# The drain of a mixture and attention stage, written out batch by batch

## The edit

The seven steps of the drain are taken out of `steps`. In their place each engine gets a list of calls, one function per operation and batch, in an order of its own. Each batch of the drain has a PSUM bank of its own (`late_bank`), and buffers of its own in the memory of the mixture's weights, which are dead by then. The second norms are taken for two batches in one instruction on GpSimd (`second_root`). ScalarE takes over the shifts of both norms, the bias of the exponential, the negated maximum of the logits, the shares (`rows_weighed`) and the places (`rows_placed`); the first two and the last two came from GpSimd and VectorE. SyncE loads the context and mask of the last two batches ahead of the last eight steps into memory of their own. Both scatters of a batch are calls of their own, each with the three waits. Outside the drain nothing else changes (an empty function in the first stage goes).

```diff
@@ middle_phase
+    FIRST = B - GB
...
+    def late_bank(b):
+        return (5, 6, 4, 2, 0, 1, 3)[b - FIRST + 3]
...
-        for u in range(LAG_SEND):
-            step(turns, u, (False, u < LAG_ATT, u < LAG_OUT, u < LAG_ROUTE, True))
@@ SyncE
-            for t in range(1, turns):
+            for t in range(1, turns - 1):
...
+            for n in range(2):
+                b = B - 2 + n
+                sp.dma_start(ctx_late[:, n, :, :], ...).then_inc(m["weights_in"], 16)
+                sp.dma_start(mask_late[:, n, :], ...).then_inc(m["weights_in"], 16)
+            for u in range(TURN - 2):
+                load(turns - 1, u)
+                store(turns - 1, u - 3)
...
+            store(turns - 1, TURN - 5)
+            late_rows(B - 2)
+            store(turns - 1, TURN - 4)
+            late_rows(B - 1)
+            store(turns - 1, TURN - 3)
+            late_weights(B - 2)
+            late_weights(B - 1)
...
@@ GpSimd
+            def second_root(b):
+                n = b - FIRST
+                pool.wait_ge(m["ag2"], b + 2)
+                nc.gpsimd.tensor_scalar(var_late[:, n:n + 2, :], mv_late[:, n:n + 2, 1:2], EPS, None, ALU.add).then_inc(m["eps2"], 1)
+                pool.wait_ge(m["eps2"], FIRST + n // 2 + 1)
+                nc.gpsimd.tensor_tensor(rstd_late[:, n:n + 2, :], var_late[:, n:n + 2, :], half[:]..., ALU.pow).then_inc(m["rs2"], 1)
...
+            def scatter_to(b, n):
+                pool.wait_ge(m["slots_rdy"], b + 1)
+                pool.wait_ge(m["comb_rdy"], b + 1)
+                pool.wait_ge(m["token_rdy"], b + 1)
+                nc.gpsimd.indirect_dma_start(dram["dispatch"], ...).then_inc(scattered[b % ROW_SLOTS], 16)
...
+            token(B - 6)
+            scatter1(B - 8)
+            scatter2(B - 8)
+            third_root(B - 6)
+            second_root(B - 4)
+            low_weights(B - 4)
+            low_weights(B - 3)
+            second_root(B - 2)
+            token(B - 5)
+            token(B - 4)
+            third_root(B - 5)
+            count_rows(B - 7)
+            scatter1(B - 7)
+            scatter2(B - 7)
+            third_root(B - 4)
+            count_rows(B - 6)
+            scatter1(B - 6)
+            third_root(B - 3)
+            scatter2(B - 6)
+            token(B - 3)
+            third_root(B - 2)
+            count_rows(B - 5)
...
+            token(B - 1)
+            count_rows(B - 1)
+            scatter1(B - 2)
+            scatter2(B - 2)
+            scatter1(B - 1)
+            scatter2(B - 1)
+            low_weights(B - 2)
+            low_weights(B - 1)
+            pool.wait_ge(m["w_lo_rdy"], B)
@@ TensorE
+            mixture_turned(B - 4)
+            mixture_turned(B - 3)
+            mixture_turned(B - 2)
+            mixture_turned(B - 1)
+            probs_turned(B - 5)
+            rows_turned(B - 6)
+            values(B - 5)
+            norm_turned(B - 4)
+            route(B - 6)
+            norm_turned(B - 3)
+            scores(B - 4)
+            scores(B - 3)
+            rank(B - 7)
...
@@ ScalarE
+            def exponent(b):
+                act.wait_ge(m["masked_rdy"], b + 1)
+                nc.scalar.activation(bias_late[...], max_late[...], ACT.Copy, scale=-float(D) ** -0.5).then_inc(m["eb_rdy"], 1)
+                act.wait_ge(m["eb_rdy"], b + 1)
+                nc.scalar.activation(late_probs(b), late_probs(b), ACT.Exp, bias=bias_late[...], ...).then_inc(m["exp_rdy"], 1)
...
+            def rows_weighed(b):
+                act.wait_ge(m["sumw_rdy"], b + 1)
+                nc.scalar.activation(rows[:, b % ROW_SLOTS, AT_W:AT_W + E], unscaled[:], ACT.Copy, scale=first_w[:]).then_inc(m["comb_rdy"], 1)
...
+            def high_weights(b):
+                act.wait_ge(m[f"w_in{b % 2}"], of_two(b))
+                nc.scalar.activation(w_hi[...], w_raw[:, b % 2, :], ACT.Copy).then_inc(m["w_hi_rdy"], 1)
...
+            high_weights(B - 4)
+            high_weights(B - 3)
+            third_mean(B - 6)
+            exponent(B - 5)
+            third_rows(B - 6)
+            probs_copied(B - 5)
+            second_shift(B - 4)
...
+            exponent(B - 4)
+            norm_copied(B - 2)
+            exponent(B - 3)
+            probs_copied(B - 4)
+            rows_placed(B - 7)
+            rows_weighed(B - 7)
...
@@ VectorE
...
+            def chosen_of(b):
+                dve.wait_ge(m["which_rdy"], 2 * b + 2)
+                dve.wait_ge(m["cum_rdy"], b)
...
+            masked_scores(B - 4)
+            masked_scores(B - 3)
+            picks(B - 7)
...
```

More of the change, by code:

```diff
@@ new lines, in scores @@
+            def scores(b):
+                pe.wait_ge(m["x2nT_rdy"], b + 1)
+                if b < B - 2:
+                    pe.wait_ge(ctxT_in[b % 2], of_two(b))
+                    keys = ctxT[:, b % 2, :, :]
+                else:
+                    pe.wait_ge(m["weights_in"], 16 * (N_W + 4))
+                    keys = ctx_late[:, b % 2, :, :]
+                for kc in range(DC):
+                    last = nc.tensor.matmul(psum[0:S, late_bank(b), 0:KV], x2nT_late[:, b - FIRST, kc, :], keys[:, kc, :], start=(kc == 0), stop=(kc == DC - 1))
+                last.then_inc(m["s1_done"], 1)
@@ new lines, in probs_turned, with values @@
+            def probs_turned(b):
+                pe.wait_ge(m["exp_rdy"], b + 1)
+                for c in range(NKC):
+                    last = nc.tensor.transpose(psum[0:KC, late_bank(b), c * S:(c + 1) * S], late_probs(b)[:, c * KC:(c + 1) * KC], ident[0:S, 0:S])
+                last.then_inc(m["pT_done"], 1)
+            def values(b):
+                pe.wait_ge(rows_in[b % 2], of_two(b))
+                pe.wait_ge(m["pT_rdy"], b + 1)
+                for c in range(NKC):
+                    last = nc.tensor.matmul(psum[0:S, late_bank(b), 0:D], late_probsT(b)[:, c, :], ctx_rows[:, b % 2, c, :], start=(c == 0), stop=(c == NKC - 1))
+                last.then_inc(m["o_done"], 1)
@@ new lines, in rows_turned, with route @@
+            def rows_turned(b):
+                pe.wait_ge(m["x3n_rdy"], b + 1)
+                for kc in range(DC):
+                    last = nc.tensor.transpose(psum[:, late_bank(b), kc * S:(kc + 1) * S], rows[:, b % ROW_SLOTS, kc * 128:(kc + 1) * 128], ident[0:S, 0:S])
+                last.then_inc(m["x3nT_done"], 1)
+            def route(b):
+                pe.wait_ge(m["x3lo_rdy"], b + 1)
+                n = 0
+                for left, right in ((xT_hi, route_whi), (xT_hi, route_wlo), (xT_lo, route_whi)):
+                    for kc in range(DC):
+                        last = nc.tensor.matmul(psum[0:S, late_bank(b), DC * S:DC * S + E], left[:, kc, b * S:(b + 1) * S], right[:, kc, :], start=(n == 0), stop=(n == 5))
+                        n += 1
+                last.then_inc(m["route_done"], 1)
@@ new lines, in rank @@
+            def rank(b):
+                pe.wait_ge(m["chosen_rdy"], b + 1)
+                pe.wait_ge(m["cum_rdy"], b)
+                if b == FIRST - 3:
+                    pe.wait_ge(m["pT_rdy"], FIRST - 1)
+                nc.tensor.matmul(late_rank(b), before[:], chosen[:], start=True, stop=False)
+                nc.tensor.matmul(late_rank(b), ones[:, 0:S], cum[:], start=False, stop=True).then_inc(m["rank_done"], 1)
+            mixture_turned(B - 4)
+            mixture_turned(B - 3)
@@ new lines, in _ @@
+            mixture_turned(B - 2)
[9 more added lines that the diff above has]
+            rank(B - 7)
+            norm_turned(B - 2)
+            rows_turned(B - 5)
+            probs_turned(B - 4)
+            scores(B - 2)
+            probs_turned(B - 3)
+            values(B - 4)
@@ new lines, in _ @@
+            values(B - 3)
+            norm_turned(B - 1)
+            route(B - 5)
+            rank(B - 6)
+            probs_turned(B - 2)
+            scores(B - 1)
+            rows_turned(B - 4)
+            values(B - 2)
+            rank(B - 5)
+            route(B - 4)
+            probs_turned(B - 1)
+            rows_turned(B - 3)
+            values(B - 1)
+            route(B - 3)
+            rank(B - 4)
+            rows_turned(B - 2)
+            route(B - 2)
+            rank(B - 3)
@@ new lines, in picks @@
+            def picks(b):
+                dve.wait_ge(m["rank_done"], b + 1)
+                dve.wait_ge(m["slots_rdy"], b)
+                for n, which in enumerate((first, second)):
+                    nc.vector.tensor_tensor_reduce(out=picked[:, n, :], in0=late_rank(b), in1=which[:], scale=1.0,
+                                                   scalar=0.0, op0=ALU.mult, op1=ALU.add, accum_out=slots[:, n:n + 1]).then_inc(m["pick_rdy"], 1)
+            third_stats(B - 6)
+            add_mixture(B - 4)
```

347 lines of the change are left out of this document (343 added, 4 removed).

## What the kernel has to compute

```python
x = x + xattn0(ctx, layernorm(x), ...)          # 16 heads, 375 context rows a batch
x = x + ffn0(layernorm(x), ...)                 # 8 experts, each weighed by its share of all choices
x = x + xattn1(layernorm(x), ctx, ctx, mask)    # softmax(q k^T / 16 + mask) v, one head
x = x + ffn1(layernorm(x), ...)                 # two of 8 experts a row, weights from a softmax over the two
```

## Where the time went without the edit

| | us |
|---|---|
| median of 3 runs | 984.41 |
| lowest, highest | 982.87, 990.5 |
| the profiled execution | 987.03 |
| its span, first to last instruction | 984.9 |
| TensorE busy, share of the span | 91% |
| VectorE, ScalarE, GpSimd | 74%, 55%, 56% |

### Profiler output for the unedited kernel

How to read it: one execution, slowest core, us unless ns; L and a number is a source line. 1 busy time by engine, 2 the same in 40 slices (tenths; PEclk the granted TensorE clock), 3 DMA queues, 4 the chain that set the end, 5 groups by cost and what they waited for, 6 DMA issues and landing times. The chain is left out here.

```text
span 984.9 us, 31478 instructions
## 1 busy us (share of the span) xinstructions
PE 900.4 (91%) x10664; PEld 668.7 (68%) x10664; DVE 730.3 (74%) x2071; ACT 543.4 (55%) x1068; POOL 551.4 (56%) x897
## 2 busy tenths in 40 slices
PE   4799999999999999986999999999976399999993
PEld 2477777777777777754466666666644289889892
DVE  6688888888888888866778888888865356666773
ACT  3377777777777777654044444444443065555551
POOL 6655555565555555401037777777776535556536
PEclk9899999999999999987999999999996599999997
DMA  5644554445444454331565555665552348786535
GB/s 157 178 128 142 144 147 134 135 144 147 125 139 141 142 142 144 94 105 47 141 179 174 183 186 186 189 191 184 175 190 90 120 100 197 176 187 105 96 64 59
DMA packets 107278, 140.56 MB, mean 143 GB/s; under 512 B 23929, under 2 KB 92592, under 8 KB 106928
## 3 DMA queue, kind: packets, MB, share of 16 engines
q1 hardware_dynamic: 94594, 121.38, 41.3%
q0 software_dynamic: 12528, 17.18, 9.7%
HBM read 93.38 MB, written 38.35 MB: 134 GB/s over the span
## 5 line engine op out<-in xcount | busy, mean ns | idle before, releaser
L999 DVE TENSOR_REDUCE smax<-psum 112x2 f32<-112x750 f32 x240 | 216.3, 933 | 24.5 <-PE psum L439 24.4
L840 ACT ACTIVATE probsT<-psum 125x896 f32<-125x896 f32 x173 | 158.7, 917 | 22.0 <-PE psum L454 20.6
L2035 POOL DMA_INDIRECT out_dram<-y,token_at x63 | 101.6, 1612 | 93.9 <-DMA out_dram<-y,token_at 42.2
L1733 DVE SCALAR_TENSOR_TENSOR acc<-psum,neg_bias,acc 128x448 f32<-128x448 f32 x112 | 75.9, 680 | 10.9 <-PE psum L1556 9.3
L1475 POOL DMA_INDIRECT dispatch_dram<-rows,slots_at x64 | 64.0, 1000 | 28.4 <-issue 28.4
L439 PE MATMUL psum<-k_stack,q_stack 63*128 63x375 f16 x480 | 69.3, 326 | 3.9 <-DVE smax L999 2.8
L1556 PE MATMUL psum<-xT_hi,we_hi 128*128 128x448 f16 x256 | 70.2, 356 | 1.1 <-ACT we_hi L1655 1.1
L476 PE MATMUL psum<-probsT,v_aug 125*32 125x112 f32 x2688 | 70.2, 260 | 0.1
L1556 PE MATMUL psum<-xT_lo,we_hi 128*128 128x448 f16 x256 | 69.8, 355 | 0.0
L1556 PE MATMUL psum<-xT_hi,we_lo 128*128 128x448 f16 x256 | 69.7, 354 | 0.0
L476 PEld LDWEIGHTS psum<-probsT,v_aug 125*32 125x32 f32 x2688 | 63.5, 110 | 8.9 <-ACT v_aug L866 8.5
(11 more groups left out here) (298 smaller groups left out, 2448.3 us busy)
## 6 DMA issues: line engine op xcount, KB each, us to landing
k_stack<-k_hi_dram SPq DMA_DIRECT2D x64, 188.0 KB, 2.8
we<-in_ctxT_dram SPq DMA_DIRECT2D x32, 375.0 KB, 3.5
ctxT<-in_ctxT_dram SPq DMA_DIRECT2D x32, 375.0 KB
ctx_rows<-in_ctx_dram SPq DMA_DIRECT2D x32, 375.0 KB
w_raw<-in_w_dram SPq DMA_DIRECT2D x32, 256.0 KB, 3.9
rows_e<-dispatch_dram SPq DMA_DIRECT2D x24, 272.0 KB
k_hi_dram<-k_hi SPq DMA_DIRECT2D x32, 188.0 KB, 2.8
k_lo_dram<-k_lo SPq DMA_DIRECT2D x32, 188.0 KB, 2.7
```

The lines of the kernel that those rows point to most:

```text
L840: nc.scalar.activation(probsT[:, p, c, hg, :, :, :].rearrange("p k h q -> p k (h q)"), psum[0:KC, 0:2, 0:4 * S], ACT.Exp, scale=float(HD) ...
L999: nc.vector.reduce_max(smax[:, (u - LAG_B) % 2, 2 * (s % 4) + s // 4::PAIRS], psum[0:S, pair_bank(s):pair_bank(s) + 2, 0:KV], AX.X).then_i ...
L1733: nc.vector.scalar_tensor_tensor(out, psum[:, mix_bank(t, u, k), 0:GT], neg_bias[:, hc, e:e + 1], out, ALU.max, ALU.add).then_inc(m["acc_r ...
L2035: nc.gpsimd.indirect_dma_start(dram["out"], bass.IndirectOffsetOnAxis(token_at[:, unit // PAIR % TOKEN_TURNS, unit % PAIR:unit % PAIR + 1] ...
```

## Forecast, written ahead of the run

GpSimd's queue was taken to bound the drain: 720.79 + 38.5 work + 8.7 waits = 768.0, against the table at 775.60, so 7.6 us earlier; 984.41 - 7.6 = 976.8 us, range 971.0 to 983.5.

## Measured

The edit saved 0.59% of the run time.

The kernel after takes 980.74 us (median of 20 runs, 977.42 to 985.99), the kernel before in 20 runs 986.53 (982.87 to 991.58). The ratio is 0.9941, 95% interval 0.9924 to 0.9958: 5.8 us less, where the forecast had 7.6. The profiled execution of the kernel after took 985.51 us with a span of 983.7, some 4.8 above its median; I come to where those lie. First the same two windows as in the earlier trace rows.

What follows compares the result with a forecast made beforehand.

Steps and rivals of the forecast that it cites:

- GpSimd's sum: GpSimd's own work in the drain: sixteen scatters at 1.50, roots, low halves, tokens and counts, 38.5 us.
- GpSimd's waits: GpSimd's idle time in the drain for other engines' results: 8.7 us, between 4 and 12.
- (1): Drain's head: ScalarE's split waits for B-3's weights, delaying B-5's exponential; GpSimd waits 2.0 us for B-5's third root.
- (2): GpSimd's count of B-7 needs ranks that TensorE takes behind the scores of B-4 and B-3: waits 4.0 us.
- (3): GpSimd's scatters of B-7 wait for shares and slots, on ScalarE behind two exponentials and two copies: 1.2 us.
- (4): Smaller GpSimd waits: third norms of B-4 and B-2, count and slots of B-6; 1.5 us together.
- rival D: SP holds the queues up: last two batches' context rows asked for late, 1 or 2 us each; within C's 0.14.
- C: ScalarE paces the drain, its short chains waiting on their own results: 5 us come back, 981.8; chance 0.14 with D.
- The end: Drain's end: last count 759.7, table 766.0, GpSimd ends the stage at 768.0, so it ends 7.6 us earlier.
- the table written after GpSimd's last call: Sign, listed under wrong, that the stage's end is a chain, not GpSimd's queue.
- B: TensorE stays at 1.2 GHz in the drain: stage ends 3.1 us later than now, 987.5; chance 0.08.
- A: GpSimd is hardly starved: scatters cost 1.44 each, waits are 4, 13.2 us earlier, 971.2; chance 0.28.

Runs made afterwards that it cites:

- e4: Kernel after with the shares and slots of the last seven batches back on GpSimd ahead of each count; 981.85 us, ratio 0.995.
- e2: Kernel after with ScalarE's split of B-3 behind B-5's exponential and copied probabilities, TensorE's values of B-5 ahead of B-6's turned rows; 978.35 us, ratio 0.9922.
- e3: Kernel after with the context rows of the last two batches loaded early into memory of their own; 979.91 us, ratio 0.9928.
- e7: Kernel before with the last two batches' low halves computed once more on GpSimd behind its last scatter; 988.53 us, ratio 1.0029.
- e1: Kernel after with loads, splits and low halves of the last two batches moved into GpSimd's wait for B-2's third root; 978.51 us, ratio 0.993.
- e11: Kernel after with e1's and e2's edits and 27 unread multiplications in TensorE's idle times at the drain's head; 975.33 us, ratio 0.990.
- e6: Kernel after with e1's and e2's edits and early context rows, asked for behind B-3's weights, context and mask; 977.17 us, ratio 0.9897.
- e13: e6 with 27 unread multiplications in TensorE's idle times at the drain's head; 974.76 us, ratio 0.990 to the kernel before.
- e5: Kernel after with the second roots on GpSimd one batch at a time instead of paired; 979.88 us, ratio 0.993.
- e10: Kernel after with 42 unread multiplications on TensorE in its idle time ahead of B-5's probabilities; 976.90 us, ratio 0.9918.

## Afterwards

### Why the prediction was right, and where it failed

*Size and side.* 980.74 where 976.8 was forecast, inside the range; within 1%, the side that had most of the chance. Of the 3.9 us between them 2.1 lie in the base, a median of three runs that was 2.1 under that of twenty, and 1.8 in the gain, 5.8 for 7.6. GpSimd's queue with its waits came out almost to the number: its last low half ends at 767.86, forecast 768.0. The next two paragraphs show that this was luck in good part. And e4 limits the reading: three quarters of the work given back to that queue fell into waits, so what GpSimd waits for sets the last count more than its own work does.

*GpSimd's sum: too high by 4.8 us.* From 720.49 to 767.86 are 47.4 us, of which 13.7 are waits that name another engine or a DMA; the rest, 33.7, stands against 38.5. A scatter was taken at 1.50. Three satisfied waits cost nothing that shows: the group has 15.7 us of work in 16 and 3.2 of idle time without a releaser ahead of 12 of them, 0.17 to 0.31 each, so about 1.2 a scatter. The second root of two columns takes 0.95 as assumed.

```profile
L1628 POOL DMA_INDIRECT dispatch_dram<-rows,slots_at x16 | 15.7, 983 | 6.5 <-issue 3.2 <-ACT rows L2008 1.9 <-ACT slots_at L2013 1.0
...
L1597 POOL TENSOR_TENSOR we<-we,half 112x2 f32<-112x2 f32 x2 | 1.4, 713 | 0.2
```

*GpSimd's waits: too low by 5.0 us, 8.7 for 13.7.* (1) 2.0, measured 2.50, and e2 shows the split as its cause. (2) 4.0, measured 2.55: TensorE's clock came back early in the scores. (3) 1.2, measured 1.94. (4) 1.5, "my least certain term": the third roots of B-2 and B-1 alone wait 4.9, where the term had 0.2, so the sign "nearly gapless later" failed. Ahead of them TensorE waits for context rows that land 6.5 us after SP asks for the first; in e3, with the rows early, TensorE does not wait. This is rival D, which had 1 or 2 us each as a part of C. That the sum came out to 0.2 us is luck: two errors of about 5 us that cancel.

*The end: the step that failed.* "the table 6.26 later, 766.0. So after the change GpSimd ends the stage", with low halves whose place at the end costs only their own length. The term is the table's 6.26: it measured 9.08, since VectorE stood still for 3.00 us beside those low halves. So the end of the stage is the table again, at 769.64, 1.8 after GpSimd, and these 1.8 are what the drain of 54.25 has over the forecast 52.4. e7 makes the standstill without the change, e1 takes it away. The prediction's list had the sign of it, "the table written after GpSimd's last call". Its other remark on the pair holds: without the low halves at the end the landing of the last scatter shows, by the half microsecond seen in e1.

Here the trace agrees with a rule that I had left out. The Trainium skill, "SBUF — State Buffer", section "Who interferes with whom", says that VectorE and GpSimd share a pair of ports, and that a VectorE instruction with two inputs from SBUF contends with a GpSimd instruction that reads it, the pair being an exclusive lock. In e7 and in the kernel after the one that waits is such an instruction, and it ends 0.02 to 0.04 us after GpSimd's. Two tensors are not a needed condition, though. In e11 an operation on one tensor and one number a row, both in SBUF, stands too, 0.67 us where it takes 0.22 elsewhere, and ends 0.03 after GpSimd's low halves at the head; e6 and e13 show the same (0.65 and 0.66).

```profile
724.54 2.27 POOL L1608 TENSOR_TENSOR w_lo<-w_raw,w_hi 128x512 f16<-128x512 f32 x2
...
726.17 0.67 DVE L2337 TENSOR_SCALAR first<-iota,top_at 112x8 f32<-112x8 f32 x1
```

*The other engines and the rivals.* ScalarE's small operations cost 0.19 with an immediate and 0.28 with a tensor operand, as bounded; it set the pace at two places, the exponential and the shares of B-7, not throughout (C). B did not come: the clock fell and came back. A's price for a scatter, 1.44, was too high as well, and its waits of 4 were far too low.

*The parts of the change.* The shares and slots off GpSimd are 0.9 us of the drain's 5.7 (e4), the paired roots none that shows (e5). What is left, 4.9, belongs to the order written by hand, with its bank and buffers for each batch and SP's early loads, and to the small operations moved to ScalarE besides shares and slots; these weren't taken apart.

### What to carry to other kernels

When work of GpSimd is moved to the end of a stage, look at what VectorE does beside it: elementwise work on two operands there can hold up a chain of tiny operations that depends on none of it, and in the kernels looked at here it held it up until the last GpSimd instruction of the pair had ended. Put it where VectorE reads PSUM or waits anyway. A load moved ahead in a queue moves everything behind it; here an early load of rows delayed weights, and early rows and weights together delayed stores whose landing frees a buffer. And a saving on a queue that waits later is worth only what the next wait leaves: 3.4 us of work off GpSimd were 0.9.

### What I had not expected of the hardware

- VectorE's operation begins to stand 0.6 to 0.7 us before GpSimd's low half is shown to start (764.90 and 765.60; 771.82 and 772.43 in e7), while a scatter of GpSimd still runs by its row (764.64 for 0.94 in the kernel after). The Trainium skill, "GPSIMD Engine Reference", section "Instruction dispatch", says that a GpSimd core starts its share of the next instruction when its own share of the last is done; by that the low half would have begun on some cores. No run here shows it.
- An idle time of TensorE went on costing after its end: with the 5.29 us filled by unread work, which brings no data earlier, the count of B-7 came 2.3 us earlier (e10).
- The same instruction stream at the head came out with the clock back at different points (values of B-5 in 2.53 to 2.87 us, the scores in 2.78 to 3.04 in kernels that hardly differ there), which moves a count by one us from execution to execution.
